# Stacked queries by way of device memory, and side work of an attention half moved to other units

**Profile.** The page is one execution under the profiler, slowest core; times in us unless marked ns, Lnnn a source line. Parts: engine busy times, 40 slices in busy tenths (PEclk is TensorE's granted clock), DMA queues, the critical chain, the costliest instruction groups (busy, mean ns, idle before and its releaser), DMA issues.

```text
span 1411.1 us, 37144 instructions
## 1 busy us (share of the span) xinstructions
PE 1191.2 (84%) x15602; PEld 703.9 (50%) x15602; DVE 987.1 (70%) x1573; ACT 822.1 (58%) x1218; POOL 447.1 (32%) x577
## 2 busy tenths in 40 slices
PE   3267778888888876775889999999999999999986
PEld 1223333334444444443566666666666666666652
DVE  5636567667585747577867788777787777877755
ACT  2177778788887554432555655566555665555641
POOL 1104030202012424455654343333433334333410
PEclk8578889999999989886999999999999999999997
DMA  3011110111101221211121111011110110101101
GB/s 94 5 39 40 41 38 21 28 26 22 31 21 35 49 50 40 46 23 45 25 60 30 25 29 25 21 25 27 26 25 21 25 32 22 25 21 25 32 6 60
DMA packets 35989, 45.16 MB, mean 32 GB/s; under 512 B 12240, under 2 KB 18288, under 8 KB 35824
## 3 DMA queue, kind: packets, MB, share of 16 engines
q1 hardware_dynamic: 35824, 42.79, 12.7%
HBM read 7.90 MB, written 2.10 MB: 7 GB/s over the span
## 4 chain that ended last, share of the span: by engine, by line
PE 46%; DVE 5%; issue 1%; ACT 1%; DVEq 0%; ACTq 0%
PE psum L1206 8%; PE psum L1342 7%; PE psum L1295 5%; PE psum L1226 4%; PE psum L1317 4%; PE psum L1281 4%; PE psum L1216 4%; PE psum L1368 3%; DVE ffn_neg_max L1691 2%; PE psum L1266 1%; PE psum L1303 1%; PE psum L1272 1%; ACT ffn_hn L1547 1%; PE psum L1334 1%; PE psum L1238 1%
## 5 line engine op out<-in xcount | busy, mean ns | idle before, releaser
L721 ACT ACTIVATE att_probs<-psum 128x1024 f32<-128x1024 f32 (+2 forms) x384 | 355.3, 992 | 157.9 <-PE psum L565 156.4
L1638 POOL TENSOR_TENSOR ffn_rot<-ffn_rot,ffn_rot_sin 128x512 f32<-128x512 f32 x128 | 160.2, 1274 | 382.9 <-DVE ffn_rot L1669 382.9
L609 PE MATMUL psum<-att_probs,att_v 128*32 128x256 f32 (+3 forms) x3712 | 212.7, 358 | 4.2 <-DVE att_probs L846 3.1
L565 PE MATMUL psum<-att_q_stack,att_k_parts 64*128 64x512 bf16 (+4 forms) x1280 | 147.5, 307 | 60.3 <-ACT att_probs L721 38.6
L846 DVE TENSOR_TENSOR att_probs<-att_probs,att_causal_mask 128x1024 f32<-128x1024 f32 (+1 forms) x80 | 86.6, 1090 | 115.3 <-ACT att_probs L721 115.3
L609 PEld LDWEIGHTS psum<-att_probs,att_v 128*32 128x32 f32 x3712 | 99.3, 114 | 75.6 <-issue 45.0
L565 PEld LDWEIGHTS psum<-att_q_stack,att_k_parts 64*128 64x128 bf16 x1280 | 44.9, 96 | 167.3 <-ACT att_probs L721 101.8
L488 POOL TENSOR_TENSOR att_rot<-att_qk 128x1280 f32<-128x1280 f32 x6 | 17.4, 2902 | 297.6 <-ACT att_qk L752 297.6
L1520 ACT ACTIVATE ffn_max_t<-psum 68x128 bf16<-68x128 bf16 x64 | 17.5, 273 | 151.4 <-PE psum L1254 151.2
L1527 ACT ACTIVATE ffn_probs<-psum 128x1024 f32<-128x1024 f32 x64 | 65.7, 1026 | 59.1 <-PE psum L1281 59.1
L468 POOL TENSOR_TENSOR att_probs<-att_probs,att_local_mask 128x480 f32<-128x480 f32 (+1 forms) x48 | 67.8, 1419 | 99.3 <-ACT att_probs L721 99.2
(11 more groups left out here) (217 smaller groups left out, 2508.5 us busy)
## 6 DMA issues: line engine op xcount, KB each, us to landing
ffn_v_back<-ffn_v SPq DMA_DIRECT2D x120, 130.0 KB, 2.3
att_q_stack<-att_q_high SPq DMA_DIRECT2D x192, 32.0 KB, 2.0
att_q_stack<-att_q_mid SPq DMA_DIRECT2D x192, 32.0 KB, 2.0
att_q_stack<-att_q_low SPq DMA_DIRECT2D x128, 32.0 KB, 2.0
xres<-in_hidden SPq DMA_DIRECT2D x4, 512.0 KB, 4.2
out<-ffn_qk_t SPq DMA_DIRECT2D x3, 512.0 KB, 3.2
tail_f_wqkv<-in_f_wqkv SPq DMA_DIRECT2D x1, 768.0 KB, 4.6
tail_space<-in_f_wqkv SPq DMA_DIRECT2D x1, 768.0 KB, 6.2
```

What stands on the lines that cost most here:

```text
L565: ins = T.matmul(psum[:, banks[i] + at:banks[i] + at + width], k_parts[rows, p % 3, j, kt * P:(kt + 1) * P], q_stack[rows, turn % 2, j, q0 ...
L609: ins = T.matmul(psum[32 * g:32 * g + V_PAD, (4 + cc) * BANK + lo - cc * BANK: (4 + cc) * BANK + hi - cc * BANK], v[:, p % 4, kt, g, shift ...
L721: act.activation(probs[:, n % E_BUFS, 2 * j:2 * j + 2, 0:width], ps2((step % 2) * 2).rearrange("p (h c) -> p h c", h=2)[:, :, 0:width], AC ...
L1638: steps.did(pool.tensor_tensor(out, out, halves(k.rot_sin[:, n % 2, :])[:, :, 1 - half, :], ALU.add), g["added"] if half else None)
```

**Timings so far.**

| | before |
|---|---|
| time, median of 3 runs | 1412.62 us (1412.34 to 1413.05) |
| the profiled execution: its time, its span | 1413.18 us, 1411.1 us |
| busy: TensorE, VectorE, ScalarE, GpSimd | 1191.2, 987.1, 822.1, 447.1 us |
| DMA: packets, bytes | 35989, 45.16 MB |

**Task.**

```python
h = _layernorm(x, axis=-1) * (1 + ca) + sa
# per sequence, twice: global (causal), then local (0 <= i - j < 32)
q, k = rope(q, base), rope(k, base)
q, k = qk_norm(q), qk_norm(k)          # x * rsqrt(mean(x*x) + 1e-6), per head of 8
scores = jnp.einsum('bhqd,bhkd->bhqk', q, k) / np.sqrt(HD)
probs = jax.nn.softmax(jnp.where(mask, scores, -1e30), axis=-1)
x = x + merge_heads(jnp.einsum('bhqk,bhkd->bhqd', probs, v)) @ wo
```

**Modification.** From the second phase on, the parts of the queries are first written to device memory, eight transfers a phase, in the order in which the stack wants them, and one transfer per turn brings the stack back. In the first phase the gather stays as it was, 16 transfers a turn, but each part is sent as soon as it is there, terms before halves. The tables move side work to other units.

```diff
-LN_AT = (-14, -8, 16, 41)
-QKV_AT = (-10, 2, 27, 52, 77, 102, 127, 156)
-OUT_AT = ((23, 45, 48, 51), (70, 76, 95, 98), (101, 120, 123, 126), (145, 148, 151, 153),
-          (167, 169, 171, 173), (179, 181, 183, 185), (187, 189, 191, 193))
-POST_AT = (179, 187)
+LN_AT = (-14, -8, 10, 36)
+QKV_AT = (-10, 2, 27, 52, 77, 102, 128, 156)
+OUT_AT = ((24, 46, 49, 52), (71, 77, 96, 99), (102, 121, 124, 127), (146, 149, 152, 155),
+          (168, 169, 171, 172), (178, 180, 182, 184), (187, 189, 191, 193))
+POST_AT = (173, 185)
-RELAXED = dict(square=0, reduce=3, roots=4, scale=6, transpose=9, evacuate=10, project0=12, copy0=13, project1=15, copy1=16,
-               head_square=16, cos=17, head_reduce=19, head_roots=20, sin=20, newton=21, add=21, rotate=23, k_split=24,
-               q_transpose=27, q_hi=28, q_lo=29, k_transpose=31, k_hi=32, k_lo=32)
+RELAXED = dict(square=0, reduce=3, roots=6, scale=7, transpose=10, evacuate=10, project0=13, copy0=14, project1=16, copy1=17,
+               head_square=17, cos=18, head_reduce=20, head_roots=23, sin=21, newton=23, add=22, rotate=26, k_split=27,
+               q_transpose=29, q_hi=30, q_lo=31, k_transpose=32, k_hi=33, k_lo=33)
...
-LAST = dict(square=0, reduce=1, roots=2, scale=3, transpose=5, evacuate=5, project0=7, copy0=7, project1=9, copy1=9,
-            head_square=9, cos=10, head_reduce=10, sin=11, add=12, head_roots=12, newton=13, rotate=13, k_split=14,
-            q_transpose=19, q_hi=19, q_lo=19, k_transpose=21, k_hi=21, k_lo=21)
+LAST = dict(square=0, reduce=1, roots=2, scale=3, transpose=6, evacuate=6, project0=8, copy0=8, project1=10, copy1=10,
+            head_square=10, cos=11, head_reduce=11, sin=12, add=13, head_roots=13, newton=14, rotate=15, k_split=15,
+            q_transpose=18, q_hi=18, q_lo=18, k_transpose=20, k_hi=20, k_lo=20)
...
-POST_STEPS = (dict(gate=0, stats=4, roots=6, norm=7, shift=8, transpose=16, evacuate=16),
-              dict(gate=0, stats=4, roots=5, norm=5, shift=6))
+POST_STEPS = (dict(gate=0, stats=3, roots=5, norm=6, shift=7, transpose=12, evacuate=12),
+              dict(gate=0, stats=3, roots=5, norm=5, shift=6))
...
+    q_rows = nc.dram_tensor("q_rows", (len(PHASES), GROUP, 2 * P, S), BF16, kind="Internal").ap()
...
+    def gather(engine, turn, j, term):
+        p, r = divmod(turn, GROUP)
+        row = r * P // GROUP + 2 * j * HEAD_DIM
+        engine.dma_start(q_stack[term::TERMS, turn % 2, j, :],
+                         q_parts[term // PARTS][row:row + 2 * HEAD_DIM, p % 2, :]).then_inc(gathered[turn % 2], 16)
...
+                if p == 0:
+                    if turn >= 2:
+                        sp.wait_ge(scores_done, STEPS * (last_unit[turn - 2] + 1))
+                    for term in range(TERMS):
+                        if turn == 0 and term == 0:
+                            sp.wait_ge(hi_ready, 1)
+                        if turn == 0 and term in (PARTS, 2 * PARTS):
+                            sp.wait_ge(q_split_ready, term // PARTS)
+                        for j in range(2):
+                            gather(sp, turn, j, term)
+                    continue
                 if r == 0:
-                    sp.wait_ge(hi_ready, 2 * p + 1)
-                    sp.wait_ge(q_split_ready, p + 1)
-                if turn >= 2:
-                    sp.wait_ge(scores_done, STEPS * (last_unit[turn - 2] + 1))
-                for j in range(2):
-                    rows = slice(r * P // GROUP + 2 * j * HEAD_DIM, r * P // GROUP + (2 * j + 2) * HEAD_DIM)
+                    by_term = q_rows[p].rearrange("r (x c) s -> (r x) c s", c=TERMS)
                     for term in range(TERMS):
-                        sp.dma_start(q_stack[term::TERMS, slot, j, :],
-                                     q_parts[term // PARTS][rows, p % 2, :]).then_inc(gathered[slot], 16)
+                        if term == 0:
+                            sp.wait_ge(hi_ready, 2 * p + 1)
+                        if term in (PARTS, 2 * PARTS):
+                            sp.wait_ge(q_split_ready, 2 * p + term // PARTS)
+                        sp.dma_start(by_term[:, term], q_parts[term // PARTS][:, p % 2, :]).then_inc(q_spread, 16)
+                    sp.wait_ge(q_spread, 16 * TERMS * p)
+                sp.wait_ge(scores_done, STEPS * (last_unit[turn - 2] + 1))
+                sp.dma_start(q_stack[:, slot], q_rows[p, r].rearrange("(j x) s -> x j s", j=2)).then_inc(gathered[slot], 16)
...
-                    if p >= 2:
-                        for turn in (GROUP * (p - 1) - 2, GROUP * (p - 1) - 1):
-                            act.wait_ge(gathered[turn % 2], PER_GATHER * (turn // 2 + 1))
+                    if p == 2:
+                        for turn in (GROUP - 2, GROUP - 1):
+                            act.wait_ge(gathered[turn % 2], gathers_of(turn))
+                    if p > 2:
+                        act.wait_ge(q_spread, 16 * TERMS * (p - 2))
...
-                    c.did(V.tensor_copy(mid, q_rest))
+                    c.did(V.tensor_copy(mid, q_rest), q_split_ready)
```

More of the change, by code:

```diff
@@ L355, in attention_stream @@
     rnorm_ready, rot_ready = sem("rnorm_s"), sem("rot_ready")
-    k_split_ready, q_split_ready = sem("k_split"), sem("q_split")
+    k_split_ready, q_split_ready, q_spread = sem("k_split"), sem("q_split"), sem("q_spread")
+    q_rows = nc.dram_tensor("q_rows", (len(PHASES), GROUP, 2 * P, S), BF16, kind="Internal").ap()
     qt_in_psum, kt_in_psum, hi_ready, lo_ready = sem("qt_in_psum"), sem("kt_in_psum"), sem("hi_ready"), sem("lo_ready")
@@ L447, in _, with gathers_of @@
                 slot = turn % 2
-                if r == 0:
-                    sp.wait_ge(hi_ready, 2 * p + 1)
-                    sp.wait_ge(q_split_ready, p + 1)
-                if turn >= 2:
-                    sp.wait_ge(scores_done, STEPS * (last_unit[turn - 2] + 1))
-                for j in range(2):
-                    rows = slice(r * P // GROUP + 2 * j * HEAD_DIM, r * P // GROUP + (2 * j + 2) * HEAD_DIM)
-                    for term in range(TERMS):
-                        sp.dma_start(q_stack[term::TERMS, slot, j, :],
-                                     q_parts[term // PARTS][rows, p % 2, :]).then_inc(gathered[slot], 16)
-        PER_GATHER = 16 * 2 * TERMS
+                if p == 0:
[9 more added lines that the diff above has]
+                    continue
+                if r == 0:
+                    by_term = q_rows[p].rearrange("r (x c) s -> (r x) c s", c=TERMS)
+                    for term in range(TERMS):
+                        if term == 0:
[6 more added lines that the diff above has]
+                sp.dma_start(q_stack[:, slot], q_rows[p, r].rearrange("(j x) s -> x j s", j=2)).then_inc(gathered[slot], 16)
+        def gathers_of(turn):
+            return sum(16 * 2 * TERMS if other < GROUP else 16 for other in range(turn % 2, turn + 1, 2))
         @block.gpsimd
@@ L550, in scores @@
                 if n == first_unit[turn] and j == 0:
-                    pe.wait_ge(gathered[turn % 2], PER_GATHER * (turn // 2 + 1))
+                    pe.wait_ge(gathered[turn % 2], gathers_of(turn))
                     if r == 0:
```

**Effect.** Run time went down by 2.9%.

| | before | after |
|---|---|---|
| time, median | 1412.48 us (1411.91 to 1413.05, 4 runs) | 1372.38 us (1367.77 to 1375.94, 4 runs) |
| profiled execution: time, span | 1413.18, 1411.1 us | 1367.77, 1366.0 us |
| mean granted clock of TensorE | 0.933 | 0.952 |
| DMA: bytes | 45.16 MB | 59.79 MB |

The ratio is 0.9714, 95% interval 0.968 to 0.9748: 40.1 us less by the medians.

A forecast was written before the change was run, and what follows sets the result against it. The prediction took the queue filling the stacked queries to bound the local phases, with no other engine full. Its terms, -20 - 3 - 7 + 3 = -27 us, gave 1386 us, range 1370 to 1402.

The forecast's parts named there:

- The sign: Whole kernel: faster by over 0.2% at chance 0.93, within 0.2% at 0.03, slower at 0.04.
- the main mechanism: Local phases: the queue's 16 gather issues per three-unit turn set the pace; one 512 KB transfer per turn removes the wait.
- Local phases, 20 us of the 29.7 us wait for the gather: Four local phases, about 455 to 610 us: TensorE's 29.7 us gather wait should go, counted as 20 us saved.
- That faster units would lay bare side work on VectorE: Local phases: DVE already 32 to 36 us busy of 50, so 20 of the 29.7 us were counted.
- The start, 3 us: First gather, a 15.1 us wait: still 16 transfers, but issues start before middle and low parts are ready, 3 us less.
- The roots (the square roots on ScalarE) issued later behind their sums, 7 us in the global phases: Global phases: roots move from one to three or two units behind sums; 7 us saved of ScalarE's 20.0 us head-sum wait.
- The second phase's wait for its stack, 3 us more because its query copy comes two units later: Second phase: query copy two units later, only four before use, so its 5.8 us wait grows by about 3 us.
- The chain of eight writes and then the read, up to 17 + 4 us: Each phase from the second: 256 KB writes take up to 17 us, the read 4; most phases have the time.
- The case on the other side: Spread and read, 21 us, bare at second and three local phases: 84 us against 50.6 removed, near 1446; slower 0.04.

**Why the prediction was right or wrong.**

The prediction was 1386 us, 27 us less, with a range of 1370 to 1402; the kernel took 1372.4, 40 less. The sign and the main mechanism held; the sum was too small.

The main cause of the measured outcome is the number of transfer issues in the local phases. Before, one queue had to issue 16 transfers of 0.59 us for every turn of three units, 9.4 us of a turn's mean 11.7 (187.5 us for 16 turns), and TensorE waited 29.7 us for them to land. After, one transfer a turn takes 0.37 us to issue and 3.6 to land, and that wait is gone. With the local stack read back in 16 transfers again, over the same path and with the same bytes, TensorE waited 47.3 us for them, the kernel took 1413.95 us, the time of before, and its local phases 204.2 us in place of 161.0. With the new stacking and the old tables, 24 of the 40 us were there; with the old gather and the new tables, 13.5. The stage figures below are from single profiled executions, and that of the changed kernel is its fastest, so they add up to 45 us.

Step by step:

- *Local phases, 20 us of the 29.7 us wait for the gather.* Mis-sized: they gave 26.5 us. The new stacking alone gave 19.2 of them with the old tables, near the forecast, but not as it was worked out: TensorE's idle time fell by 13.8 us and the busy time of the same matmuls by 5.2. With the new tables as well the idle time had fallen by 18.8 us in all and the busy time by 7.2 us, 138.2 to 131.1 us, at a granted clock of 0.93 in place of 0.86. That clock was not the luck of one execution: the changed kernel with its roots put back earlier, in two versions, had 0.93 and 0.94 there, in 162.0 and 161.1 us. I counted waits and left out that busy time, too, shrinks when TensorE stands less. The same term runs the other way in the kernel that reads the local stack back in 16 transfers: busy 143.7 us in a local stage of 204 us at 0.82. I took busy time for a constant; it is not. The 29.7 us also lie in all of the local phases, 442 to 629 us, and not only in the 455 to 610 us that the forecast named.
- *That faster units would lay bare side work on VectorE.* Right, and the new tables are what limited it: TensorE waited 14.2 us for the output projection's steps on VectorE in the local phases before, 20.1 with the new stacking and the old tables, and 10.7 with the new ones. The local phases were 168.3 and 161.0 us with the two tables, so the tables gave 7.3 us here, and 4.3 with the old gather. The forecast gave them nothing.
- *The start, 3 us.* Measured 3.4 (first scores at 74.1 us after, 77.5 before), with the new stacking alone as well.
- *The roots (the square roots on ScalarE) issued later behind their sums, 7 us in the global phases.* Mis-sized and not explained as I had it. Of the 20.0 us that I took for ScalarE's waits there, only 15.0 lay in the global phases, and ScalarE was busy for 0.81 of them as a whole and not 0.85. The global phases gave 11.5 us: 8.5 with the new tables alone, 4.7 with the new stacking alone. Of the 11.5, 5.9 us are again TensorE's busy time, at 0.96 in place of 0.94. Later head roots put alone into the old tables took away the whole 15.0 us wait and gained 2.2 us there. The later roots are nonetheless needed by the new tables: with the roots of the rows and of the heads both put back two units, the changed kernel lost 18 us in the global phases, of it 12 by the row roots. In the trace the new tables place the key split just ahead of the row sums on VectorE, and a root issued early then waits for both. Which of the other moved steps gives the tables their 8.5 us was not tried.
- *The second phase's wait for its stack, 3 us more because its query copy comes two units later.* Nearly cancelled: 6.0 us against 5.8. The two units' delay cost 3.6 with the old gather (9.4), and 3.3 with the new one (6.0 against 2.7 with the old tables); the shorter chain from split to stack gave as much back.
- *The chain of eight writes and then the read, up to 17 + 4 us.* Over-sized. From the first write's issue to the first read's it took 10.4, 9.9 and 8.0 us in the three spreads of the local phases (the first from 442.9 to 453.3 us), and no local phase of the changed kernel waited for its stack; with the old tables one did, for 4.0 us. The writes overlap each other; their landing times do not add. The case on the other side, 1446 us, rested on that sum and was far off.

TensorE's idle time in both stretches together fell by 23.9 us, and the forecast's terms for them come to 24. That is in part luck: 5.0 us of it came in the local phases with the new tables, which the forecast left out, and removing the head roots' wait alone gained much less than it counted.

The Trainium skill bears on two of these. Its page "Perfetto Trace Analysis", section "What "DMA-bound" means", names as one form of it an issuing engine whose track is solid with DMA slices, descriptor generation and not data movement. The trace agrees in the main: before the change the DMA engines were busy only 0.20 of the local stage, while the queue spent 9.4 us of a mean local turn of 11.7 us on issues, which is much of the time but not all of it. Its page "DMA: Bandwidth & Descriptors", section "Anatomy of one DMA", fits a transfer issued from GpSimd by 2.0 us plus its bytes at 436 GB/s, and adds that the completion can take long when device memory is written. By that fit a 512 KB read would be 3.2 us and a 256 KB write 2.6, both estimates. The transfers here, issued from the sync engine, took 3.6 us for the read, and for the writes 2.4 us at the median in one spread and 4.6 in the two that followed right behind a read. So this trace shows writes as short as the fit; that their longer times come from the load beside them fits the rows but was not tried.

**What to carry to other kernels.**

When a queue spends most of its time on issues and its transfers land quickly, count issues, not bytes: here a detour that moved 14.6 MB more won, as it made one issue out of sixteen. When a wait of TensorE is priced, look at the granted clock of the stretch as well, since the matmuls that remain get shorter. And do not price a wait by its length until it is known what would stop the engine next: a 15.0 us wait was worth 2 us in one set of tables, and 14.8 us of waiting was worth 12 in another, more than half of it in matmuls that ran at a lower clock.

**What the runs showed of the hardware.**

- A write of 256 KB to device memory landed in 2.4 us at the median in a spread issued in three bursts with no read in flight, and in 4.6 us in two spreads of eight in a row, right behind a 512 KB read; such a read took 3.6 us. In the kernel that reads back in 16, eight in a row behind 32 KB reads took 2.4 to 3.5 us. So the same write had no one landing time; that the 512 KB read ahead of it made the difference was not tried by itself.
- The issue of one transfer took 0.59 us for 32 KB on 16 partitions, from on-chip or device memory alike, and 0.37 us for 512 KB on 128 partitions, from device memory: a larger transfer was the cheaper one to issue.
- Executions of one kernel differed with the clock they were granted: the changed kernel's four took 1367.8, 1370.0, 1374.8 and 1375.9 us at mean clocks of 0.952, 0.948, 0.945 and 0.943. The kernel before spread by 1.1 us in the four runs beside them, and by 4.5 us in thirteen others. What decides the clock from run to run stays open.
